# One routing pass over both sequences, and a longer lag of the down projections, in an attention and mixture-of-experts kernel on eight cores

## The chip, the cores and the metric

The kernel runs on one Trainium2 chip, as one program on its 8 cores. Each core works on two of the sixteen sequences, and the cores exchange nothing. The metric is the time on the device of the slowest core, in microseconds (us); lower is better. PE is TensorE (matrix products), DVE is VectorE, ACT is ScalarE, POOL is GpSimd, and SP is SyncE, whose queue issues nearly all transfers here.

## What is computed

Per sequence of 512 tokens of width 128, in float32:

```
xn  = layernorm(x)
q, k, v = xn @ Wq.T + bq, xn @ Wk.T + bk, xn @ Wv.T + bv        # 16 heads of 8
att = softmax(causal(q k / sqrt(8) + alibi)) v @ Wo.T + bo
s   = sigmoid(xn @ gate_w.T)                                    # 32 experts, 4 groups of 8
choice = s + gate_bias
groups = the 2 groups with the largest sum of their two best choices
top  = the 8 best choices in those groups
w    = 2.5 * s[top] / sum(s[top])
ffn  = sum over top of w * down_e(silu(gate_e(xn)) * up_e(xn))  # inner width 64
     + down_s(silu(gate_s(xn)) * up_s(xn))                      # shared, inner width 128
out  = x + att + ffn
```

## The kernel before

**Units.** The feed-forward part computes every expert for every token and multiplies by a weight that is zero for the experts not chosen. Two experts of inner width 64 make a pair of 128 rows; with the shared expert that is `UNITS` = 17 units a sequence, 34 in all (`ALL_UNITS`), numbered k; unit 0 and unit 17 are the shared expert. `project_unit(k)` on PE makes gate and up projections, three matmuls each (a product in three passes of rounded and remainder parts), into two of four PSUM banks that alternate. ACT's `gate(k)` applies silu into a slot of the ring `hidden` (17 slots of 512 columns), DVE's `hide(k)` multiplies by the up projection, POOL's `weigh(k)` multiplies by the routing weights of that pair, and PE's `down(k)` adds up the down projection in `sums_ps`. The gate projection of unit k waits for `gate(k - 2)`, its up projection for `hide(k - 2)`.

**Order.** No scheduler is at work. Each engine's program is written out as a loop over `STEPS` (from `schedule()`), and the tables of numbers in `program` say after which unit k each other piece of work stands on its engine: `XT1` and `LOGITS` (transposing the inputs of sequence 1, gate logits of each sequence), `ROUND_W_AT` (ACT rounds a chunk of expert weights), `NORMALISE_AT` (statistics, normalisation and remainder of sequence 1 on DVE), `ROUTING_AT` (the twelve pieces of a routing round on DVE), `SPREAD_AT` (transposing the routing weights, ACT's copy, SP's dump to DRAM), `QK_AT` and `VALUES_AT` (query, key and value projections on PE), `ROWS_AT` (SP copies the split keys and queries from `kq_split` into rows), `K_APART_AT`, `MAXIMA_AT`, `MAX_TURN_AT`, `Q_APART_AT` (preparation and row maxima of the first group of heads). `LAG` is the unit after which weighing begins in the tables, two units a step; `down` trails weighing by `DOWN_LAG` = 3 units. Engines wait for each other by semaphores alone, each in its own order.

**Routing.** A round is twelve pieces of small DVE operations, from `score_experts` to `weigh_experts`; `then()` makes DVE wait for its own last result. There is one round for each sequence. SP then writes the transposed weights to DRAM and reads them back spread over 64 partitions (`spread_weights`), two units a chunk, into a ring of four chunks that lies in `raw`, the buffer of the raw expert weights, which is free once POOL has split them (`split_w`).

**Attention.** Head groups n = 0 to 7 (4 heads each, 4 groups a sequence) go through maxima, scores, exponentials and products in a loop behind the units; the exponentials are kept in the slots of `hidden`. `project_values(b)` on PE waits until every earlier use of the two projection banks has been read. `round_qk(n)` on ACT reads those banks; for the keys of sequence 1 (n = 2) it first waits for all row copies of sequence 0, since it overwrites `kq_split`.

Of the kernel before, what the change touches and what calls it, by code (L numbers as in the profile page):

```python
# [44 lines left out]
LAG, END_LAG = 15, 2  # L45
HIDDEN_RING = 17
# [48 lines left out]
def program(nc, dram):  # L95
    with ExitStack() as outer:
# [37 lines left out]
        weights = hidden[:, 0:TILES * PER, :].rearrange("p (n j) s -> p n j s", n=TILES)  # L134


        with ExitStack() as inner:
# [13 lines left out]
            TG = TILES * N_GROUP  # L151
# [5 lines left out]
            group_score = early("group_score", [P, TILES, N_GROUP])  # L157
            beats = [early(f"beats{d}", [P, TILES, N_GROUP + d]) for d in (1, 2, 3)]
            net = [early(f"net{d}", [P, TILES, N_GROUP]) for d in (1, 2, 3)]
            group_on = early("group_on", [P, TILES, N_GROUP])  # L160
            top8 = early("top8", [P, TILES, TOP_K])
            w_sum = early("w_sum", [P, TILES])
# [36 lines left out]
        wt_out, spread_in = [sem(f"wt_out{b}") for b in range(B)], [sem(f"spread_in{n}") for n in range(SPREAD_RING)]  # L199
# [21 lines left out]
        LAST_ROUND = ALL_UNITS - HIDDEN_RING  # L221
# [12 lines left out]


        early = [(-1, 0, ("xt", 0)), (XT1, 0, ("xt", 1))] + [(k, 1, ("logits", b)) for b, k in enumerate(LOGITS)] + [(k, 2, ("wt", b)) for b, k in enumerate(SPREAD_AT)]
        MISC = [use for _, _, use in sorted(early)] + [("ffn", 0), ("max", 0)]
# [43 lines left out]
        def _(sp):  # L281
# [17 lines left out]
            def spread_weights(c):  # L299
# [5 lines left out]
                assert k >= SPREAD_AT[b]  # L305
# [15 lines left out]
            for k, weighing in STEPS:  # L321
                if k in SPREAD_AT:
# [4 lines left out]
                    if b == 0:  # L327

                        sp.wait_ge(w_split, 2 * len(W_CHUNKS))
                        for sent in range(SPREAD_RING):  # L330
                            spread_weights(sent)
# [27 lines left out]
        def _(pool):  # L359
# [36 lines left out]
            for c in range(1, len(W_CHUNKS)):  # L396
                split_w(c)
# [923 lines left out]
```

## Time and profile before

| | us |
|---|---|
| median of 3 timed runs | 199.29 |
| lowest, highest | 197.93, 213.86 |
| the profiled execution, its own time | 196.72 |
| its span on the slowest core (192.7 to 195.0 over the cores) | 195.0 |

| engine | busy us | share of the span | instructions |
|---|---|---|---|
| PE | 176.7 | 91% | 872 |
| DVE | 128.7 | 66% | 263 |
| POOL | 111.6 | 57% | 117 |
| ACT | 103.5 | 53% | 203 |

The times are of one execution on the core that took longest. A busy share is an average over stages: the units take the first 105 us, the attention loop the rest. In a timeline a row gives the start, the duration and the work, and in square brackets how long the engine had been idle before and whose work ended that. Ends of matmuls are modelled, so two neighbours overlap in the rows. A line such as L741 is a line of the kernel before.

### The profile page before, as it was taken

To read this page: it belongs to the slowest core of one execution; us is meant where nothing else is said; L and a number is where in the kernel's file an instruction comes from. 1 tells how busy PE (TensorE), PEld (TensorE's weight loads), DVE (VectorE), ACT (ScalarE), POOL (GpSimd) and SP (SyncE) were. 2 spreads that over 40 slices of the span, in tenths; PEclk is the share of its full clock that TensorE was granted. 3 is DMA by queue.
4 is the path that set the end of the run, shared out by engine and by line. 5 is a ranking of instruction groups with operands and counts; after the bars stand their busy time and mean duration, and the time that the engine had idled before them with its cause. 6 is when DMAs were issued, how large, how long until landed. Compare 5 with 4: busy or idle time off the path is not lost.

```text
span 195.0 us, 2726 instructions; the slowest of 8 cores (192.7 to 195.0 us)
## 1 busy us (share of the span) xinstructions
PE 176.7 (91%) x872; PEld 107.8 (55%) x872; DVE 128.7 (66%) x263; ACT 103.5 (53%) x203; POOL 111.6 (57%) x117
## 2 busy tenths in 40 slices
PE   5795878997999979999999999999998999998993
PEld 2274545864775646666666554646464557462442
DVE  1439999998533385354585299798888887885202
ACT  2385434563123241312355358787877876877860
POOL 3649411028942999972556717869695949534200
PEclk9998799999999999999999999999999999999999
DMA  4899500079989257992000003031301201000001
GB/s 116 213 300 219 169 2 0 30 208 235 235 201 241 69 174 197 211 219 62 0 0 3 0 0 73 10 63 21 74 6 37 49 0 54 5 0 0 0 3 54
DMA packets 11750, 17.32 MB, mean 89 GB/s; under 512 B 1976, under 2 KB 5432, under 8 KB 11576
## 3 DMA queue, kind: packets, MB, share of 16 engines
q1 hardware_dynamic: 11688, 16.63, 34.5%
q0 software_dynamic: 48, 0.52, 1.2%
q8 instruction: 7, 0.11, 0.2%
q14 instruction: 7, 0.06, 0.1%
HBM read 13.35 MB, written 0.66 MB: 72 GB/s over the span
## 4 chain that ended last, share of the span: by engine, by line
PE 63%; DVE 19%; ACT 7%; issue 4%; DMA 3%; SPq 2%; DVEq 0%; ACTq 0%
PE sums_ps L1006 14%; PE score_pair L1056 10%; DVE gate_up L763 7%; PE sums_ps L1083 6%; PE quad L1035 5%; PE quad L939 5%; PE quad L941 5%; PE quad L940 5%; ACT kq_rows L485 3%; DMA raw<-in_wu 3%; PE quad L1024 3%; PE misc_ps L935 2%; ACT hidden L562 2%; DVE hidden L741 2%; PE score_pair L1035 1%
## 5 line engine op out<-in xcount | busy, mean ns | idle before, releaser
L562 ACT ACTIVATE hidden<-score_pair 128x512 f32<-128x512 f32 x76 | 43.7, 597 | 18.8 <-PE score_pair L1056 16.6
L384 POOL TENSOR_TENSOR hidden<-hidden,raw 128x512 f32<-128x512 f32 x32 | 40.9, 1304 | 13.1 <-DVE hidden L741 10.6
L471 ACT ACTIVATE hidden<-quad 128x512 f32<-128x512 f32 x34 | 20.4, 600 | 50.5 <-PE quad L941 50.4
L741 DVE TENSOR_TENSOR hidden<-quad,hidden 128x512 f32<-128x512 f32 x34 | 23.3, 689 | 27.2 <-PE quad L941 23.9
L939 PE MATMUL quad<-xt_hi,gate_up 128*128 128x512 f32 x66 | 34.4, 521 | 6.0 <-DVE hidden L741 6.0
L786 DVE TENSOR_REDUCE parts<-quad 128x4 f32<-128x1024 f32 x28 | 33.9, 1222 | 8.0 <-PE quad L1035 7.7
L410 POOL TENSOR_TENSOR gate_up<-kq_rows,const 128x512 fp32r<-128x512 f32 x31 | 33.5, 1097 | 3.2 <-ACT kq_rows L485 3.2
L1056 PE MATMUL score_pair<-gate_up,kq_rows 120*128 120x512 f32 (+1 forms) x76 | 31.9, 452 | 3.0 <-DVE gate_up L763 2.7
L1006 PE MATMUL sums_ps<-hidden,wd 128*128 128x512 f32 x68 | 32.8, 592 | 0.0
L434 POOL TENSOR_SCALAR_AFFINE_SELECT hidden<-hidden 128x512 f32<-128x512 f32 x28 | 17.8, 634 | 21.7 <-ACT hidden L562 21.7
L941 PE MATMUL quad<-xt_lo,gate_up 128*128 128x512 f32 x66 | 26.6, 403 | 0.0
L940 PE MATMUL quad<-xt_hi,gate_up 128*128 128x512 f32 x66 | 26.5, 402 | 0.0
L1035 PE MATMUL quad<-gate_up,kq_rows 120*128 120x512 f32 x70 | 23.9, 409 | 0.1
L1056 PEld LDWEIGHTS score_pair<-gate_up,kq_rows 120*128 120x128 f32 (+1 forms) x76 | 13.9, 190 | 16.4 <-ACT hidden L562 6.8
L1083 PE MATMUL sums_ps<-hidden,values 128*32 128x256 f32 (+3 forms) x240 | 21.4, 437 | 0.4 <-ACT hidden L562 0.4
L763 DVE TENSOR_SCALAR gate_up<-kq_rows,const 128x512 fp32r<-128x512 f32 x22 | 19.5, 927 | 2.9 <-ACT kq_rows L485 2.5
L939 PEld LDWEIGHTS quad<-xt_hi,gate_up 128*128 128x128 f32 x66 | 12.7, 193 | 15.5 <-DVE hidden L741 9.3
L1006 PEld LDWEIGHTS sums_ps<-hidden,wd 128*128 128x128 f32 x68 | 12.6, 189 | 7.5 <-issue 4.9
L940 PEld LDWEIGHTS quad<-xt_hi,gate_up 128*128 128x128 f32 x66 | 12.8, 194 | 5.8 <-issue 4.1
L1035 PEld LDWEIGHTS quad<-gate_up,kq_rows 120*128 120x128 f32 x70 | 13.2, 190 | 3.3 <-issue 1.0
L374 POOL TENSOR_TENSOR gate_up<-raw,gate_up 128x512 fp32r<-128x512 f32 (+2 forms) x10 | 10.9, 1114 | 6.4 <-ACT gate_up L450 6.4
L941 PEld LDWEIGHTS quad<-xt_lo,gate_up 128*128 128x128 f32 x66 | 12.7, 192 | 3.0
(138 smaller groups left out, 200.7 us busy)
## 6 DMA issues: line engine op xcount, KB each, us to landing
raw<-wt_rows SPq DMA_DIRECT2D x32, 256.0 KB, 5.0
kq_rows<-kq_split SPq DMA_DIRECT2D x24, 128.0 KB, 3.1
wd<-in_wd SPq DMA_DIRECT2D x1, 1088.0 KB, 12.9
raw<-in_wg SPq DMA_DIRECT2D x3, 256.0 KB, 6.7
raw<-in_wu SPq DMA_DIRECT2D x3, 256.0 KB, 7.9
x_rows<-in_x SPq DMA_DIRECT2D x2, 256.0 KB, 4.8
kq_rows<-in_fixed POOLq DMA_DIRECT2D x1, 512.0 KB, 10.8
out<-result SPq DMA_DIRECT2D x1, 256.0 KB, 2.3
```

The lines of the kernel that those rows point to most:

```text
L384: pool.tensor_tensor(slot, slot, spread[:, c % SPREAD_RING, r % CHUNK, :], ALU.mult).then_inc(weighted, 1)
L410: pool.tensor_tensor(out[n % 2][:, j, :], rows[n % GROUPS].bitcast(F32), mask, ALU.mult).then_inc(done, 1)
L562: act.activation(weights[:, kb, :, qb * P:(qb + 1) * P], bank("score", n, p).rearrange("p (j q) -> p j q", j=PER), ACT.Exp).then_inc(score ...
L763: V.tensor_scalar(out[n % 2][:, j, :], rows[n % GROUPS].bitcast(F32), const[:, own + j:own + j + 1], None, ALU.mult).then_inc(done, 1)
L786: V.tensor_reduce(out[:, (4, 5, 3, None, 2)[r], :], ps.rearrange("p i (j k) -> p j i k", j=PER), AX.XY, ALU.max, negate=True).then_inc(don ...
L939: pe.matmul(out, lhs[0], rhs[0], start=True, stop=False)
L940: pe.matmul(out, lhs[1], rhs[0], start=False, stop=False)
L941: return pe.matmul(out, lhs[0], rhs[1], start=False, stop=True)
L1006: pe.matmul(ffn_ps[:, :], wd[:, tile(u)], hidden[:, k % HIDDEN_RING, :], start=u == 0, stop=u == UNITS - 1).then_inc(summed, 1)
L1035: last = pe.matmul(out.rearrange("p (j k) -> p j k", j=PER), q_rows[g][0:ROWS, tile(qb)], k_apart[n % 2][0:ROWS, :, tile(kb)], start=True, ...
L1056: last = pe.matmul(out.rearrange("p (j q) -> p j q", j=PER), k_rows[n % GROUPS][rows, tile(kb)], q_apart[n % 2][rows, :, tile(qb)], start= ...
L1083: last = pe.matmul(out[32 * j:32 * j + 32, (first - start) * P:(end - start) * P], values[:, b, at:at + 32], weights[:, kb, j, first * P:e ...
```

## The change

Routing is done in one round for both sequences, over eight token tiles instead of four, so each of its operations has twice the elements (MAX8 and MATCH_REPLACE8, one for each tile, are eight instead of four). It stands at units 7 to 17, where the two rounds stood at 0 to 8 and 12 to 20. Statistics, normalisation and remainder of sequence 1 move from units 8, 9, 11 to 1, 3, 6; its transposes from 11 to 5, its logits from 12 to 6. On POOL its `inverse_deviation` moves ahead of the splits of weight chunks 2 to 4. The weights of both sequences are transposed, copied and dumped together at unit 19 (before at 10 and 21). Weighing and down projections begin seven units later (`LAG` 22 for 15), the ring `hidden` has 24 slots for 17, and the exponentials take slots from its end. Values are projected at 20 and 22 in place of 17 and 18, and some of the first maxima, scores and the rounding of a weight chunk move by a place or more.

```diff
-LAG, END_LAG = 15, 2
-HIDDEN_RING = 17
+LAG, END_LAG = 22, 2
+HIDDEN_RING = 24
...
-        weights = hidden[:, 0:TILES * PER, :].rearrange("p (n j) s -> p n j s", n=TILES)
+        weights = [hidden[:, HIDDEN_RING - (n + 1) * PER:HIDDEN_RING - n * PER, :] for n in range(TILES)]
...
-            TG = TILES * N_GROUP
+            TG = ALL_TILES * N_GROUP
...
-        XT1, LOGITS, SPREAD_AT = 11, (0, 12), (10, 21)
-
-        ROUND_W_AT, ROUND_ATTENTION_AT = (1, 3, 4), 7
-        SPLIT_ATTENTION_AT, QK_AT, VALUES_AT, ROWS_AT = 10, ((12, 13), (19, 21)), (17, 18), (12, 13, 15, 18)
-
-        K_APART_AT, MAXIMA_AT, MAX_TURN_AT, Q_APART_AT = ((21, 22, 22, 22), (25, 29, 33, 31)), (23, 24, 25, 27, 28), 30, (31, 31, 30, 31)
-
-        MAXIMA_BEFORE, SCORES_BEFORE, EXPONENTIALS_BEFORE = (1, 2), (1, 4), (2, 2)
-
-        NORMALISE_AT = (8, 9, 11)
-        ROUTING_AT = ((0, 0, 1, 1, 3, 3, 4, 5, 6, 6, 7, 8), (12, 12, 12, 12, 12, 12, 12, 13, 13, 17, 19, 20))
...
+        XT1, LOGITS, SPREAD_AT = 5, (0, 6), 19
+
+        ROUND_W_AT, ROUND_ATTENTION_AT = (1, 2, 4), 7
+        SPLIT_ATTENTION_AT, QK_AT, VALUES_AT, ROWS_AT = 10, ((12, 13), (19, 21)), (20, 22), (12, 13, 15, 18)
+
+        K_APART_AT, MAXIMA_AT, MAX_TURN_AT, Q_APART_AT = ((21, 22, 22, 22), (25, 29, 33, 31)), (24, 25, 26, 27, 28), 30, (31, 31, 30, 31)
+
+        MAXIMA_BEFORE, SCORES_BEFORE, EXPONENTIALS_BEFORE = (1, 3), (6, 9), (2, 2)
+
+        NORMALISE_AT = (1, 3, 6)
+        ROUTING_AT = (7, 9, 10, 11, 12, 12, 13, 14, 15, 16, 17, 17)
...
-                if k in SPREAD_AT:
-                    b = SPREAD_AT.index(k)
-                    sp.wait_ge(misc_free, MISC_FREE["wt", b])
-                    sp.dma_start(dram["wt"][b].rearrange("e (t p) -> t e p", t=TILES), wt[:, b, :]).then_inc(wt_out[b], 16)
-                    sp.wait_ge(wt_out[b], 16)
...
+                if k == SPREAD_AT:
+                    sp.wait_ge(misc_free, MISC_FREE["wt", 0])
+                    for b in range(B):
+                        sp.dma_start(dram["wt"][b].rearrange("e (t p) -> t e p", t=TILES), wt[:, b, :]).then_inc(wt_out, 16)
+                    sp.wait_ge(wt_out, B * 16)
...
-            for c in range(1, len(W_CHUNKS)):
+            split_w(1)
+            inverse_deviation(1)
+            for c in range(2, len(W_CHUNKS)):
                 split_w(c)
-            inverse_deviation(1)
...
-                        act.wait_ge(summed, LAST_ROUND + (kb + 1) * PER)
+                        act.wait_ge(summed, HIDDEN_RING - kb * PER)
```

Three places show what stands where. First POOL, from the splits of the expert weights (`gate_up<-raw,gate_up`) to the first weighings (`hidden<-hidden,raw`), before:

```order
L374 TENSOR_TENSOR gate_up<-raw,gate_up 128x384 x2
L374 TENSOR_TENSOR gate_up<-raw,gate_up 128x512 x6
L367 TENSOR_TENSOR rstd<-var_eps,const 128x4
L389 TENSOR_TENSOR kq_split<-passing,kq_split 128x512 x2
L384 TENSOR_TENSOR hidden<-hidden,raw 128x512 x9
```

The same place of POOL in the changed kernel:

```order
L371 TENSOR_TENSOR gate_up<-raw,gate_up 128x384 x2
L364 TENSOR_TENSOR rstd<-var_eps,const 128x4
L371 TENSOR_TENSOR gate_up<-raw,gate_up 128x512 x6
L386 TENSOR_TENSOR kq_split<-passing,kq_split 128x512 x4
L381 TENSOR_TENSOR hidden<-hidden,raw 128x512 x32
```

The second `rstd` (`inverse_deviation(1)`) now stands ahead of six splits, and the 32 weighings stand in one piece behind all four splits of keys and queries.

Second DVE, from the first gated product (`hidden<-quad,hidden`, one for each unit) on, before:

```order
L741 TENSOR_TENSOR hidden<-quad,hidden 128x512
L668 TENSOR_SCALAR th<-th 128x128
L669 TENSOR_TENSOR choice<-th,gate_b 128x128
L673 TENSOR_TENSOR hi<-choice 128x64
L674 TENSOR_TENSOR lo<-choice 128x64
L741 TENSOR_TENSOR hidden<-quad,hidden 128x512
L677 TENSOR_TENSOR hi<-hi 128x32
```

The same place of DVE in the changed kernel:

```order
L739 TENSOR_TENSOR hidden<-quad,hidden 128x512 x2
L636 BN_STATS stats<-x_rows 128x6 x4
L639 BN_AGGR mean_var<-stats 128x2 x4
L641 TENSOR_SCALAR var_eps<-mean_var 128x4
L739 TENSOR_TENSOR hidden<-quad,hidden 128x512 x2
L650 TENSOR_SCALAR passing<-x_rows,mean_var,rstd 128x128 x4
L739 TENSOR_TENSOR hidden<-quad,hidden 128x512 x3
L654 TENSOR_TENSOR xt_lo<-xt_raw,xt_hi 128x512
L739 TENSOR_TENSOR hidden<-quad,hidden 128x512
L666 TENSOR_SCALAR th<-th 128x256
```

The statistics and the normalisation of sequence 1 stand where the first routing round stood, and routing begins after the eighth product.

Third SP's queue, from the first dump of routing weights (`wt_rows<-wt`) on; `raw<-wt_rows` are the spreads, `kq_rows<-kq_split` the row copies. Before:

```order
L325 DMA wt_rows<-wt 4x32x128
L308 DMA raw<-wt_rows 64x2x512 x8
L318 DMA kq_rows<-kq_split 32x1024
L318 DMA kq_rows<-kq_split 32x2x512 x2
L318 DMA kq_rows<-kq_split 32x1024
L318 DMA kq_rows<-kq_split 32x2x512 x2
L318 DMA kq_rows<-kq_split 32x1024
L318 DMA kq_rows<-kq_split 32x2x512 x2
L308 DMA raw<-wt_rows 64x2x512 x4
```

The same place of SP in the changed kernel:

```order
L316 DMA kq_rows<-kq_split 32x1024
L316 DMA kq_rows<-kq_split 32x2x512 x2
L316 DMA kq_rows<-kq_split 32x1024
L316 DMA kq_rows<-kq_split 32x2x512 x2
L316 DMA kq_rows<-kq_split 32x1024
L316 DMA kq_rows<-kq_split 32x2x512 x2
L316 DMA kq_rows<-kq_split 32x1024
L316 DMA kq_rows<-kq_split 32x2x512 x2
L323 DMA wt_rows<-wt 4x32x128 x2
L306 DMA raw<-wt_rows 64x2x512 x32
```

All twelve row copies of sequence 0 now stand ahead of both dumps and of every spread.

## Rows read from the trace of the kernel before

**Rows 1.** The page's slices: span in 40 equal parts, busy tenths, granted clock.
```profile
PE   5795878997999979999999999999998999998993
PEclk9998799999999999999999999999999999999999
```
**Rows 2.** Timeline of PE: start us, us, line, operation, tiles, count, idle before.
```profile
18.23 0.79 PE L939 MATMUL quad<-xt_hi,gate_up 128*128 128x512 f32 x1 [2.10 <-DVE hidden L741]
18.82 0.63 PE L940 MATMUL quad<-xt_hi,gate_up 128*128 128x512 f32 x1
19.25 0.63 PE L941 MATMUL quad<-xt_lo,gate_up 128*128 128x512 f32 x1
...
21.79 0.50 PE L939 MATMUL quad<-xt_hi,gate_up 128*128 128x512 f32 x1 [0.64 <-DVE hidden L741]
...
26.31 0.51 PE L939 MATMUL quad<-xt_hi,gate_up 128*128 128x512 f32 x1 [1.44 <-DVE hidden L741]
...
33.98 0.33 PE L960 MATMUL misc_ps<-const,w_row 128*128 128x128 f32 x1 [0.76 <-DVE w_row L735]
...
44.99 0.50 PE L939 MATMUL quad<-xt_hi,gate_up 128*128 128x512 f32 x1 [1.56 <-DVE hidden L741]
...
73.43 0.71 PE L1035 MATMUL score_pair<-gate_up,kq_rows 120*128 120x512 f32 x2 [1.37 <-DVE gate_up L763]
```
**Rows 3.** Timeline of PE: two units in a row, unit 14, last down projections.
```profile
28.52 0.39 PE L939 MATMUL quad<-xt_hi,gate_up 128*128 128x512 f32 x1
...
29.92 0.40 PE L939 MATMUL quad<-xt_hi,gate_up 128*128 128x512 f32 x1
...
41.16 0.39 PE L939 MATMUL quad<-xt_hi,gate_up 128*128 128x512 f32 x1
...
109.74 1.88 PE L1006 MATMUL sums_ps<-hidden,wd 128*128 128x512 f32 x4
```
**Rows 4.** Timeline of DVE: `pair_off` of either round, and places of the second.
```profile
14.90 1.32 DVE L673 TENSOR_TENSOR hi<-choice 128x64 f32<-128x64 f32 x1
...
39.06 0.29 DVE L669 TENSOR_TENSOR choice<-th,gate_b 128x128 f32<-128x128 f32 x1
39.38 0.22 DVE L673 TENSOR_TENSOR hi<-choice 128x64 f32<-128x64 f32 x1
...
41.98 1.23 DVE L701 TENSOR_TENSOR net<-net 128x16 f32<-128x16 f32 x1
...
45.91 0.18 DVE L719 MATCH_REPLACE8 taken<-top,in_groups 128x32 f32<-128x32 f32 x1
```
**Rows 5.** Timeline of POOL: splits, `inverse_deviation(1)`, nine weighings.
```profile
14.85 4.99 POOL L374 TENSOR_TENSOR gate_up<-raw,gate_up 128x512 fp32r<-128x512 f32 x4 [1.51 <-ACT gate_up L450]
...
33.19 1.04 POOL L367 TENSOR_TENSOR rstd<-var_eps,const 128x4 f32<-128x4 f32 x1 [8.29 <-DVE var_eps L643]
...
74.27 11.19 POOL L384 TENSOR_TENSOR hidden<-hidden,raw 128x512 f32<-128x512 f32 x9
```
**Rows 6.** Queries by line: ns min/median/max, first and last start, of `normalise` and `set_apart`.
```profile
L652 DVE TENSOR_SCALAR passing<-x_rows,mean_var,rstd x8: 340/342/748, 7.0 to 35.2; 128x128 f32<-128x128 f32 x8
...
L763 DVE TENSOR_SCALAR gate_up<-kq_rows,const x22: 473/910/1539, 65.7 to 179.8; 128x512 fp32r<-128x512 f32 x22
```
**Rows 7.** Timeline of SP's queue: dump, spreads, row copies; us are those of issuing.
```profile
34.63 0.70 SPq L325 DMA_DIRECT2D wt_rows<-wt  x1
37.23 5.22 SPq L308 DMA_DIRECT2D raw<-wt_rows  x8
45.98 5.79 SPq L318 DMA_DIRECT2D kq_rows<-kq_split  x9
```
**Rows 8.** Landing times: of all row copies (line 318), and of the spreads (median).
```profile
DMA to landing us min/median/max: 2.3/3.1/6.2
...
raw<-wt_rows SPq DMA_DIRECT2D x32, 256.0 KB, 5.0
```
**Rows 9.** Timeline of ACT: the key projection of sequence 1 is read (`round_qk(2)`).
```profile
62.18 0.69 ACT L511 ACTIVATE passing<-score_pair,bk 128x512 f32<-128x512 f32 x1 [0.35 <-DMA kq_rows<-kq_split]
```

More of the change, by code:

```diff
@@ L711, in best_experts, with take_experts @@
-            def best_experts(b):
-                for i in range(TILES):
-                    last = V.max(top8[:, i, :], in_groups[:, b * TILES + i, :])
+                then(V.tensor_tensor(grp(in_groups), grp(choice), on, ALU.mult))
+                then(V.tensor_scalar(in_groups[:, :, :], in_groups[:, :, :], 0.0, None, ALU.add))
+            def best_experts():
+                for i in range(ALL_TILES):
+                    last = V.max(top8[:, i, :], in_groups[:, i, :])
                 then(last)
-            def take_experts(b):
+            def take_experts():
@@ L717, in take_experts @@
                 V.memset(spare[:, :], 0.0)
-                for i in range(TILES):
-                    last = V.match_replace(taken[:, b * TILES + i, :], top8[:, i, :], in_groups[:, b * TILES + i, :], NEVER)
+                for i in range(ALL_TILES):
+                    last = V.match_replace(taken[:, i, :], top8[:, i, :], in_groups[:, i, :], NEVER)
                 then(last)
-            def mark_experts(b):
-                rows = taken[:, of(b), :]
-                then(V.tensor_tensor(rows, rows, in_groups[:, of(b), :], ALU.not_equal))
-                then(V.tensor_tensor(rows, rows, th[:, of(b), :], ALU.mult))
@@ L727, in sum_weights, with mark_experts, weigh_experts @@
-            def sum_weights(b):
-                rows = taken[:, of(b), :]
+            def mark_experts():
+                rows = taken[:, :, :]
+                then(V.tensor_tensor(rows, rows, in_groups[:, :, :], ALU.not_equal))
+                then(V.tensor_tensor(rows, rows, th[:, :, :], ALU.mult))
+            def sum_weights():
+                rows = taken[:, :, :]
                 then(V.tensor_reduce(w_sum[:, :], rows, AX.X, ALU.add))
-            def weigh_experts(b):
+            def weigh_experts():
@@ L849, in _ @@
             beside = [(SPLIT_ATTENTION_AT, split_attention, None)] + list(zip(NORMALISE_AT, (variance, normalise, split_inputs), (1, 1, 1)))
-            beside += [(k, piece, b) for b in range(B) for k, piece in zip(ROUTING_AT[b], pieces)]
+            routing = list(zip(ROUTING_AT, pieces))
             for k, weighing in STEPS:
@@ L866, in _ @@
                         piece(b)
+                for at, piece in routing:
+                    if at == k:
+                        piece()
                 for j in range(PER):
@@ L955, in logits, with transpose_weights @@
                 last.then_inc(misc_full, 1)
[L957 to L960 removed]
+            def transpose_weights():
+                pe.wait_ge(has_w_row, 1)
+                take_misc("wt", 0)
+                for b in range(B):
+                    last = pe.transpose(misc_ps[:, b * P:(b + 1) * P], w_row[:, of(b), :].rearrange("p t e -> p (t e)"), ident)
+                last.then_inc(misc_full, 1)
             def transpose_ffn(b):
@@ L1082, in multiply @@
                         at = (kb * HEADS + g * PER + j) * (DH + 1)
-                        last = pe.matmul(out[32 * j:32 * j + 32, (first - start) * P:(end - start) * P], values[:, b, at:at + 32], weights[:, kb, j, first * P:end * P],
+                        last = pe.matmul(out[32 * j:32 * j + 32, (first - start) * P:(end - start) * P], values[:, b, at:at + 32], weights[kb][:, j, first * P:end * P],
                                          start=kb == 0, stop=kb == end - 1)
@@ L1143, in _ @@
                     logits(LOGITS.index(k))
[L1144 to L1145 removed]
+                if k == SPREAD_AT:
+                    transpose_weights()
                 for b in range(B):
```

81 lines of the change are left out of this document (35 added, 46 removed).

## The prediction

> **What bounds the kernel now.** I read the page's slices first. TensorE (PE) stands at 9 tenths or more from the eleventh slice (49 us) nearly to the end (three slices of 7 or 8), and its granted clock is full there; the clock is lowest in slices 4 and 5, 15 to 24 us [rows 1]. So after 49 us the kernel is PE work, and an edit can gain there only by removing PE work, of which this change removes none. What can move is the head of the program. The timeline of PE shows its holes there [rows 2]: 2.10, 0.64, 1.44, 0.76, 1.56 and, at 73 us, 1.37 us. All six end with VectorE (DVE): a gated product, the routing weights or a key row came late. These gaps run to a modelled end: the matmuls are 0.39 us long but start 0.23 apart, and the first after a hole takes 0.1 more. So each costs PE some 0.25 more than printed: 7.9 + 6 x 0.25 = 9.4. After the 2.10 hole six matmuls start 0.43 apart and not 0.23 [rows 2]: PE ran at its lower level, 6 x 0.2 = 1.2. With small holes of about 1 us in all, PE loses **11.6 us** up to its last down projections (from 109.74, 1.88 with the modelled end) [rows 3].
>
> Why DVE is late at 15 to 26 us: `pair_off` takes 1.32 us for a 64 element operation that takes 0.22 at 39 us [rows 4]. At 14.85 GpSimd (POOL) starts four splits back to back [rows 5]; at 39 it is idle. An operation of DVE with two SBUF inputs waits for the POOL operation that runs. The products (one input in PSUM) keep 0.69.
>
> **The change, part by part.**
>
> *Routing once, from unit 7.* The second round's first nine pieces but one operation took DVE from 39.06 to 46.09, with one product (0.6) and one blocked operation (1.0 too long) in between [rows 4]: 5.4. The rest (one operation before, six after, 0.2 to 0.3 each) brings it to about 7. 64 more elements add 0.07 (0.29 against 0.22) [rows 4], so twice the elements add 0.13 to each of seven 128 element operations, 1.2 in all with the smaller ones, and eight MAX8 and MATCH_REPLACE8 in place of four add 1.2: about 9.5 us, once, where two rounds were 14 plus some 6 of blocked time. With products of 11 units (6.7) and `split_attention` (0.5) DVE has 16.7 us to do in units 7 to 17, PE 11 x 1.40 [rows 3] plus two query/key projections of 0.7 = 16.8. PE may wait 0 to 1.5 us near units 16 to 19; what it waits is taken back from the row stall below, so I count it there.
>
> *Statistics, normalisation and split of sequence 1 at units 1, 3, 6.* On POOL the second `inverse_deviation` now stands before splits 2 to 4. It needs the variance, which DVE ends after product 1 (14.9) and 1.4 us of statistics: 16.4. With 1.04 us for itself and 2.5 for two 512 splits [rows 5] chunk 2 is ready at 19.9, where two splits from 14.85 made it 17.4. PE, no longer held by routing, wants unit 5 at 18.1: **1.9 us** lost. `normalise(1)` then runs under six back-to-back splits. The nearest rows: this line took 0.34 us and once, as a split began, 0.75; the key row products of line 763 took 0.47 at the shortest and up to 1.54, median 0.91, often with POOL at work [rows 6]. Bounds: not blocked, 4 operations in 1.1 us, ready at 19.2, no loss; blocked each time, 4 x 1.2 (a split is 1.25), ready at 22.7, while PE wants to transpose at 21.4: 1.3. I take **1.3**, as the one blocked row is of this very line.
>
> That row, 0.75 against 0.34, is blocking by a POOL operation that read SBUF. The Trainium skill, page "SBUF — State Buffer", section "SBUF: two separate sides", has DVE and GpSimd share one port pair as an exclusive lock, for DVE operations in a two-port mode or with two SBUF inputs; the second to start blocks fully. [...]
>
> *Row copies, weight dump, values.* Start of unit 14 to first row issue took 41.16 to 45.98, 4.8 us [rows 3, 7]: this chain (gate, `round_qk(1)`, `split_qk(1)`) keeps its places. SP now issues all 12 row copies in one go, 0.64 each [rows 7], so the last starts 7.1 later and lands 2.3 to 3.1 after [rows 8]. `round_qk(2)` at unit 20 waits for all of them (it overwrites `kq_split`); it ended its own wait on this DMA at 62.18 and took 0.69 [rows 9]. `project_values(0)` moved from unit 17 to 20, that is behind `project_qk(1, 0)`, and waits for that bank to be read. So its start is 4.8 + 7.1 + 2.7 + 0.7 = 15.3 us after that of unit 14 (14.9 to 15.7), while PE has only 7 x 1.40 + 0.8 = 10.6 to do. Loss, with the routing waits in it: **4.7 us** (4.3 to 5.1). ScalarE stands in the same wait, behind it gate 21. Before, values came at 17 and 18 and nothing on PE needed the rows so soon. `project_values(1)` behind `project_qk(1, 1)` waits for one gate and one read more: **0.6**.
>
> *Lower level of the clock.* The 2.10 hole was followed by it, the holes of 1.44 and 1.56 were not [rows 2]. The hole of 1.9 may, that of 3 to 5 us probably will: between 0 and 2 x 1.3. I take one, **1.3**.
>
> *Lag 22, ring 24.* Downs start at unit 24, fifteen stay for after the loop (six before); their number and price (two in 1.9 us at most, four matmuls) stay [rows 3]. POOL needs 32 x 1.25 = 40 us for weighing (nine took 11.19) [rows 5]. The dump queues behind the rows on SP: issue to first spread took 2.6 [rows 7], one more issue 0.65, spread landing 5.0 [rows 8]; with the rows' 12 x 0.64 = 7.7 that gives 4.8 + 7.7 + 3.3 + 0.6 + 5 = 21.4 us after unit 14. PE needs product 1 weighed at step 25, about 25.4 us after unit 14 (15.3, four units 5.6, a projection 0.7, values 1.8, the wait of 0.6, first down and maxima 1.4). POOL ends `split_qk(3)` at 22.2, so it weighs product 1 until 23.5, and stays ahead: 1.25 a unit against the 1.5 or more that PE takes for a down with half a projection. It is done at 22.2 + 40 = 62; PE has 9.5 units (13.3), 33 downs (29) and small work (5.5) after 25.4 and wants the last at 72. Cost **0**; if that cover goes, see the rival. The hole of 1.37 at 73 us goes too, since key rows are now two units ahead of the first maxima. After the downs the attention loop has the same orders on all engines, so its 84 us stay.
>
> **Sum.** Losses of after: 1.9 + 1.3 + 4.7 + 0.6 + 1.3 = 9.8, against 11.6 now: 1.8 us gained. The profiled execution took 196.72 (span 195.0 and 1.7 around it), so 194.9. The three timed runs have a median of 199.29, 2.6 above it (the lowest is 197.93): on that scale **197.5**. With the bounds, losses run from 1.9 + 0 + 4.3 + 0.6 + 0 = 6.8 to 1.9 + 1.3 + 5.1 + 0.6 + 2.6 = 11.5: a gain of 0.1 to 4.8, 194.5 to 199.2.
>
> **Rivals.**
> A, forecast: the DVE holes go and the row wait at unit 20 takes their place. 197.5.
> B, faster: the row copies cost less when no spreads are in flight beside them. If SP issues them at 0.45 us, the wait is 12 x 0.2 = 2.4 shorter, and the shorter hole keeps the clock up, 1.3; with `normalise(1)` not blocked, 1.3, it is 5 us more: 192.5. For: those nine issues stood beside eight spreads; against: they took 0.64 each, and the eight spreads, issued first, 0.65 each [rows 7], so the pace looks like SP's own.
> C, slower: the weighing stream becomes the bound. A chunk is two units' weights, 512 KB; POOL takes 2.5 us for it, and the transfers need 205 GB/s to keep up. All 16 chunks now run in one stretch of 40 us that ends some 10 us early. It decides from 2.5 + 10/16 = 3.1 us a chunk; at 3.5 (150 GB/s) it ends 16 us later, 6 behind PE: 197.5 + 6 = 203.5. Against: nine weighings in 11.19 us, fed without a wait [rows 5].
> D, the merged routing does not matter: its savings lie in DVE time that nobody waits for, and the losses come out at their upper bounds: no change, 199.3. For: my bounds leave only 0.1 us of gain at that end.
>
> **How the numbers follow.** A 0.45, B 0.2, C 0.15, D 0.2. About 2% (4 us) is what a measurement here can tell from no change. Faster by more: B and the lower sixth of A: 0.28. Slower: most of C, 0.12. Within: 0.6. The range reaches over A and D to B's 192.5 and short of C's 203.5: 192.5 to 201.5; A's own is 194.5 to 199.2.
>
> **What would show it.** Right: on PE, a hole before `wv` matmuls at unit 20 of 2.5 to 5 us, released by ScalarE, whose `passing<-score_pair` waited for the `kq_rows` DMA; one of about 2 before unit 5 ended by POOL's split; `passing<-x_rows` at 0.7 to 1.3 us each; routing operations at their short durations; POOL's 32 weighings nearly gapless, ending before 104; last down projection at 108 to 110 us. Wrong: rows landed before unit 20 ends (B); PE waits at down projections for POOL (C); an attention stretch of other than 84 us.

## The result, and the profile after

The changed kernel takes **211.54 us** (median of 4 runs, 209.29 to 213.24); the kernel before, on the same chip, 198.66. The ratio is **1.0624** (95% interval 1.0482 to 1.0765): slower, where 197.5 and no change to speak of was forecast. A few executions of every kernel fall into a slower state; the medians here hold all of them, the ratios only the others. The profiled execution took 210.69, with a span of 208.7 (before 195.0).

The page's slices (in 40 equal parts; busy tenths, granted clock) answer to [rows 1]; POOL's and DVE's busy tenths stand with them.

```profile
PE   6786899998489999902999999999999999999893
DVE  2337757996157445999264108879797888786312
POOL 3538700220209999997356131687787868652300
PEclk9999589999799999985699999999999999999999
```

PE is as full as before from slice 12 on but for one place: slices 18 and 19 (89 to 99 us) are nearly empty. DVE shows 9 there, and POOL has stood at 9 for six slices (13 to 18). The timelines of the three engines around it (start us, us, engine, line, operation, tiles, count, idle before):

```profile
83.65 13.63 DVE L793 TENSOR_TENSOR parts<-parts 128x8 f32<-128x8 f32 x1
97.31 0.17 DVE L799 CAST max_cols<-parts 128x16 fp32r<-128x16 f32 x1
97.52 0.18 DVE L801 TENSOR_TENSOR max_cols<-parts,max_cols 128x16 f32<-128x16 f32 x1
```
```profile
63.70 33.56 POOL L381 TENSOR_TENSOR hidden<-hidden,raw 128x512 f32<-128x512 f32 x27
98.38 2.67 POOL L381 TENSOR_TENSOR hidden<-hidden,raw 128x512 f32<-128x512 f32 x2 [1.12 <-DVE hidden L739]
```
```profile
88.12 0.40 PE L942 MATMUL quad<-xt_lo,gate_up 128*128 128x512 f32 x1
97.75 0.48 PE L1049 MATMUL misc_ps<-const,max_cols 128*128 128x128 f32 x1 [9.24 <-DVE max_cols L801]
98.02 3.62 PE L1009 MATMUL sums_ps<-hidden,wd 128*128 128x512 f32 x4
```

Line 793 is the first of three tiny operations of `split_maxima(0)`: a minimum over 8 elements per partition. It took 13.63 us. POOL had weighed products back to back since 63.70, and the minimum ended when POOL stopped, at 97.26, after 27 of them. POOL stopped only because products had run out, and they had run out because the gated product of unit 29 was queued on DVE behind the minimum. PE ran out of work at 88.5 and waited 9.24 us for `max_cols`. So it is on every core: the minimum takes 13.59 to 13.65 us on all eight, and PE waits 9.2 or 9.3 for it. How the same line fares elsewhere, and in the kernel before (the query by line of the changed kernel: ns min/median/max, first and last start; then the timeline row of before):

```profile
L793 DVE TENSOR_TENSOR parts<-parts x8: 156/156/13632, 83.6 to 190.6; 128x8 f32<-128x8 f32 x8
```
```profile
94.33 0.17 DVE L795 TENSOR_TENSOR parts<-parts 128x8 f32<-128x8 f32 x1
```

The stretches of 5 us (start:end, PE busy, granted clock, DMA share, GB/s) show the lost time and the clock behind it:

```profile
85.00:90.00 5.00, 3.52 (x12) 1.00 0.86 213
90.00:95.00 5.00, 0.00 (x0) 0.74 0.87 212
95.00:100.00 5.00, 2.25 (x4) 0.50 0.49 125
100.00:105.00 5.00, 5.00 (x13) 0.74 0.00 0
```

The head of the program went much as forecast. The PE rows in the first fence answer to [rows 2], the last of them to [rows 3]; the second and third fence show what DVE and ScalarE did there ([rows 6] and [rows 9]):

```profile
20.05 0.50 PE L940 MATMUL quad<-xt_hi,gate_up 128*128 128x512 f32 x1 [1.87 <-POOL gate_up L371]
...
23.85 0.47 PE L948 MATMUL misc_ps<-const,passing 128*128 128x128 f32 x1 [0.74 <-DVE passing L650]
...
54.84 2.05 PE L1022 MATMUL score_pair<-wv,xt_raw 128*128 128x128 f32 x8 [3.16 <-ACT passing L509]
...
61.71 1.13 PE L1022 MATMUL score_pair<-wv,xt_raw 128*128 128x128 f32 x8 [0.66 <-ACT passing L509]
...
120.08 5.31 PE L1009 MATMUL sums_ps<-hidden,wd 128*128 128x512 f32 x12
```
```profile
18.92 4.87 DVE L650 TENSOR_SCALAR passing<-x_rows,mean_var,rstd 128x128 f32<-128x128 f32 x4
```
```profile
54.01 0.69 ACT L509 ACTIVATE passing<-score_pair,bk 128x512 f32<-128x512 f32 x1 [2.40 <-DMA kq_rows<-kq_split]
```

The last down projections end at 125.4 where they ended at 111.6 [rows 3]: 13.8 us later, and the span is 13.7 longer. So the whole loss lies ahead of the attention loop.

### The profile page after: what moved, and what is told of

It reads as the page before. It is cut to its first block, busy times and chain, and to the rows that moved or that the text cites. A ratio compares the mean times of both kernels' runs of the same rounds, so it can differ in the third digit from the quotient of the medians.

```text
span 208.7 us, 2682 instructions; the slowest of 8 cores (204.9 to 208.7 us)
## 1 busy us (share of the span) xinstructions
PE 181.2 (87%) x872; PEld 111.6 (53%) x872; DVE 132.0 (63%) x231; ACT 103.3 (50%) x202; POOL 111.7 (54%) x117
## 4 chain that ended last, share of the span: by engine, by line
PE 59%; DVE 16%; ACT 8%; DMA 6%; SPq 6%; issue 3%; POOL 1%; ACTq 0%; DVEq 0%
PE sums_ps L1009 13%; PE score_pair L1059 9%; DVE parts L793 7%; PE sums_ps L1086 6%; PE quad L1038 5%; DVE gate_up L761 5%; DMA raw<-in_wu 5%; PE quad L940 4%; PE quad L941 4%; PE quad L942 4%; SPq L316 3%; ACT kq_rows L483 3%; PE quad L1027 2%; DVE passing L650 2%; PE misc_ps L936 2%
## 5 line engine op out<-in xcount | busy, mean ns | idle before, releaser
L381 POOL TENSOR_TENSOR hidden<-hidden,raw 128x512 f32<-128x512 f32 x32 | 40.2, 1287 | 8.4 <-DVE hidden L739 8.4
L940 PE MATMUL quad<-xt_hi,gate_up 128*128 128x512 f32 x66 | 32.9, 498 | 3.0 <-POOL gate_up L371 1.9
L1009 PE MATMUL sums_ps<-hidden,wd 128*128 128x512 f32 x68 | 33.5, 620 | 0.0
L942 PE MATMUL quad<-xt_lo,gate_up 128*128 128x512 f32 x66 | 27.4, 415 | 0.0
L941 PE MATMUL quad<-xt_hi,gate_up 128*128 128x512 f32 x66 | 27.3, 414 | 0.0
L386 POOL TENSOR_TENSOR kq_split<-passing,kq_split 128x512 fp32r<-128x512 f32 x4 | 5.5, 1381 | 33.3 <-ACT kq_split L511 33.3
L761 DVE TENSOR_SCALAR gate_up<-kq_rows,const 128x512 fp32r<-128x512 f32 x22 | 17.3, 827 | 3.0 <-ACT kq_rows L483 2.4
L1009 PEld LDWEIGHTS sums_ps<-hidden,wd 128*128 128x128 f32 x68 | 13.3, 199 | 10.4 <-issue 8.9
L940 PEld LDWEIGHTS quad<-xt_hi,gate_up 128*128 128x128 f32 x66 | 13.4, 204 | 10.1 <-POOL gate_up L371 3.5
L941 PEld LDWEIGHTS quad<-xt_hi,gate_up 128*128 128x128 f32 x66 | 13.3, 202 | 4.8 <-issue 2.7
```

The lines of the kernel that those rows point to most:

```text
L381: pool.tensor_tensor(slot, slot, spread[:, c % SPREAD_RING, r % CHUNK, :], ALU.mult).then_inc(weighted, 1)
L761: V.tensor_scalar(out[n % 2][:, j, :], rows[n % GROUPS].bitcast(F32), const[:, own + j:own + j + 1], None, ALU.mult).then_inc(done, 1)
L940: pe.matmul(out, lhs[0], rhs[0], start=True, stop=False)
L941: pe.matmul(out, lhs[1], rhs[0], start=False, stop=False)
L942: return pe.matmul(out, lhs[0], rhs[1], start=False, stop=True)
L1009: pe.matmul(ffn_ps[:, :], wd[:, tile(u)], hidden[:, k % HIDDEN_RING, :], start=u == 0, stop=u == UNITS - 1).then_inc(summed, 1)
```

## The experiments

All times are beside runs of the kernel before on the same chip (medians 197.86 to 198.88).

**1. Is it the moment at which DVE asks?** Theory S: an operation of DVE that needs the port shared with POOL waits for as long as POOL has work queued. Theory P: only a request that falls on the seam between two POOL operations loses. The edit puts `hide(29)` ahead of `split_maxima(0)`:

```
-                if k - 1 == MAXIMA_AT[-1]:
-                    split_maxima(0)
                 hide(k)
+                if k - 1 == MAXIMA_AT[-1]:
+                    split_maxima(0)
```

> The changed kernel, with one edit: on DVE the product of unit 29 stands ahead of split_maxima(0), so the 8 element operation parts<-parts is asked for about 0.65 us later than the 83.65 us of the changed kernel. Theory S (starved: a DVE operation with two SBUF inputs gets no turn while POOL has its next weighing ready, whenever it asks): it is still blocked for 10 us or more, until POOL runs out of products; PE waits about as long for max_cols; time within 2 us of the changed kernel. Theory P (the moment: only an operation that asks just as one weighing ends and the next begins is passed over): blocked for one weighing, at most 1.3 us, PE's wait of 9.2 us goes and the time falls by 9 us or more.

211.94 us, ratio 1.07 (1.0588 to 1.0811). In its trace (core 0) DVE asks in the 19th product and gets the port after the 28th:

```profile
84.01 12.45 DVE L793 TENSOR_TENSOR parts<-parts 128x8 f32<-128x8 f32 x1
```
```profile
61.65 34.78 POOL L381 TENSOR_TENSOR hidden<-hidden,raw 128x512 f32<-128x512 f32 x28
```

On core 0 the request comes at a seam again (22.36 us into products of 1.242), so this trace alone does not part the theories. On cores 4 to 7 it comes 22.8 to 22.9 us in, that is in the middle of the 19th product, and is held 11.9 us just the same (core 4; POOL's run starts at 63.62 there):

```profile
86.52 11.91 DVE L793 TENSOR_TENSOR parts<-parts 128x8 f32<-128x8 f32 x1
```

So P falls. With unit 29 ahead there was one more product to weigh, and POOL took that one too.

**2. A pause of POOL.** POOL waits, ahead of the weighing of unit 19 (its 18th, as units 0 and 1 are not weighed), until the split of the maxima is done:

```
+                if k == 19:
+                    pool.wait_ge(max_split, 1)
                 pool.wait_ge(hidden_full, k + 1)
```

> The changed kernel, with one wait added: POOL waits for the split maxima (max_split) before it weighs unit 19, the weighing that follows the one that runs when DVE asks. Both theories: parts<-parts takes at most 1.4 us, POOL idles about 0.6 us, PE's wait of 9.2 us for max_cols goes and with it the low clock after it: 9.2 + 1 to 2.5, so 199 to 202 us where the changed kernel has 211.5. Rival R (the port is not the cause, but a semaphore or a transfer): the operation stays long or another wait of 9 us appears, time as the changed kernel's.

200.48 us, ratio 1.0145 (1.006 to 1.0229): **some 10 to 11 us less than the changed kernel, by one wait added to an engine** (11.1 by the medians, 9.5 by the two ratios). The minimum takes 0.74 us here and at most 1.38 on any core, POOL's pause is 0.52 us long, and on no core does PE wait for `max_cols` any more:

```profile
84.21 0.74 DVE L795 TENSOR_TENSOR parts<-parts 128x8 f32<-128x8 f32 x1
```
```profile
63.66 21.27 POOL L383 TENSOR_TENSOR hidden<-hidden,raw 128x512 f32<-128x512 f32 x17
85.45 19.37 POOL L383 TENSOR_TENSOR hidden<-hidden,raw 128x512 f32<-128x512 f32 x15 [0.52 <-DVE max_cols L803]
```

**3. The dose.** The same wait five products later, ahead of unit 24.

> As e2_gap, but POOL's wait for max_split stands before the weighing of unit 24, five weighings later than in e2_gap. Theory S (DVE gets no turn while POOL has its next weighing ready): parts<-parts is blocked from about 84 us until POOL comes to its wait after 22 weighings, 5 to 7 us, then the three operations run at 0.2 us each; PE waits 1 to 2 us for max_cols, time 202 to 204 us. Theory H (the one wait changes something else, the place does not matter): blocked at most 1.3 us, 200.5 us.

206.46 us, ratio 1.0355 (1.0277 to 1.0432); dearer than the 202 to 204 expected, but between the two as theory S wants. PE waits 3.1 us for `max_cols`. The minimum lasts to the pause, 7.52 or 7.53 us on every core:

```profile
84.05 7.52 DVE L795 TENSOR_TENSOR parts<-parts 128x8 f32<-128x8 f32 x1
```
```profile
64.10 27.45 POOL L383 TENSOR_TENSOR hidden<-hidden,raw 128x512 f32<-128x512 f32 x22
```

**4. Which part of the change?** The kernel before, routing in two rounds, with the lag and the ring alone changed (and what goes with them: the order of the maxima and scores, the slots of the exponentials, and the first maxima ahead of the first output in the bank `misc_ps`, all as in the changed kernel):

```
-LAG, END_LAG = 15, 2
-HIDDEN_RING = 17
+LAG, END_LAG = 22, 2
+HIDDEN_RING = 24
...
-        MAXIMA_BEFORE, SCORES_BEFORE, EXPONENTIALS_BEFORE = (1, 2), (1, 4), (2, 2)
+        MAXIMA_BEFORE, SCORES_BEFORE, EXPONENTIALS_BEFORE = (1, 3), (6, 9), (2, 2)
```

> The kernel before, with only the lag (15 to 22), the ring (17 to 24 slots), the slots of the exponentials and the places of the first maxima and scores that go with them; routing stays in two rounds. SP sends the fifth chunk of spreads only at step 23, so POOL has a backlog here too when unit 29's maxima are split. Theory S: parts<-parts of the first group is blocked 4 to 9 us, time 200 to 206 us. If the lag alone is harmless and only the merged, later routing makes the backlog: not blocked more than 1.3 us, 197 to 200 us.

212.45 us, ratio 1.0644 (1.0585 to 1.0703): the whole loss without the merged routing, and more than the 200 to 206 expected. PE waits 9.0 us for `max_cols`, behind a run of 27 products as in the changed kernel, although the spreads stand at 10 and 21 here.

```profile
86.59 13.36 DVE L794 TENSOR_TENSOR parts<-parts 128x8 f32<-128x8 f32 x1
```

In the kernel before POOL's longest run of products was shorter, and the split of the maxima came at 94.33, when POOL waited for DVE product by product:

```profile
71.44 14.02 POOL L384 TENSOR_TENSOR hidden<-hidden,raw 128x512 f32<-128x512 f32 x11
...
93.07 1.28 POOL L384 TENSOR_TENSOR hidden<-hidden,raw 128x512 f32<-128x512 f32 x1 [2.79 <-DVE hidden L741]
```

**5. The row wait apart.** The version of experiment 2, with the value projections at units 17 and 18 again:

```
-((12, 13), (19, 21)), (20, 22),
+((12, 13), (19, 21)), (17, 18),
```

> As e2_gap, and the value projections back at units 17 and 18 (in the changed kernel 20 and 22). The row wait of 3.2 us at unit 20 and the 0.66 at unit 22 on PE should go, with the low clock after the first (about 1.3 us): 4 to 5 us below e2_gap if nothing else stands behind it. If ACT, which waits for the row copies itself ahead of its gate 21, holds PE at unit 22 instead, the gain is 1 us or less.

197.93 us, ratio 0.9976 (0.9935 to 1.0018): 2.5 less than experiment 2, not 4 to 5. The 3.5 us that PE waited for the row copies are gone, but a new wait stands at the same place, as DVE is at the end of its routing:

```profile
50.56 1.13 PE L1024 MATMUL score_pair<-wv,xt_raw 128*128 128x128 f32 x8 [2.42 <-DVE values L759]
```

It also puts a limit to theory S. Here POOL had to wait for spreads at 71.7, so DVE asked in its 9th to 11th product since, and each time waited for one product at most:

```profile
82.60 0.32 DVE L795 TENSOR_TENSOR parts<-parts 128x8 f32<-128x8 f32 x1
82.96 1.23 DVE L801 CAST max_cols<-parts 128x16 fp32r<-128x16 f32 x1
84.22 1.20 DVE L803 TENSOR_TENSOR max_cols<-parts,max_cols 128x16 f32<-128x16 f32 x1
```
```profile
71.72 33.06 POOL L383 TENSOR_TENSOR hidden<-hidden,raw 128x512 f32<-128x512 f32 x26 [0.31 <-DMA raw<-wt_rows]
```

**6. The port by itself, short chains.** A kernel of its own: POOL multiplies eight 128x512 tiles in a row, and DVE asks in between.

> A kernel of its own that computes nothing of the reference: 55 trials, each with a chain of 8 in-place 128x512 multiplications on POOL, all ready at once, and one DVE operation asked for during it, after a delay of 0 to 1.3 us made of copies out of PSUM. Five kinds of DVE operation: the min of 8 elements as in split_maxima, a product of 128 elements, a cast of 16, a tensor_scalar of 512 columns, one of 128 with two scalars. Theory S: kinds with two SBUF inputs wait for the end of the chain at every delay (up to 7 us), the others for one operation. Theory P: each kind waits for the running operation only (up to 1.25 us), but for the delays that end at a boundary, where it waits for the whole chain.

All 55 requests waited for the running POOL operation alone (1.58 us at most, their own time in it), at every moment tried. So theory S as first put does not hold for short chains, and P does not hold at all.

**7. Long chains.** The same with 24 operations, asked after 2, 8, 14 and 20, behind a PSUM reduction of 1.22 us.

> A kernel of its own as m1_port, that computes nothing of the reference: 16 trials, each with 24 ready in-place multiplications on POOL; DVE asks after 2, 8, 14 or 20 of them, right behind a maximum of 1024 columns out of PSUM as in the kernel. Four kinds: min of 8 elements, product of 128, cast of 16, tensor_scalar with two scalars. If a long run of ready operations on POOL is what starves DVE, the min of 8 elements waits for the end of the chain (27 us after 2, 20 after 8, 12 after 14, 5 after 20). If it is something else in the kernel, each waits for one operation, at most 1.3 us, as in m1_port.

After 2 and 8 one operation; after 14 and 20 all that is left of the chain, and all four kinds of DVE operation alike, on every core (two of the kinds, after 14):

```profile
91.83 10.93 DVE L77 TENSOR_TENSOR parts<-parts 128x8 f32<-128x8 f32 x1
...
448.54 10.99 DVE L87 TENSOR_SCALAR c<-a,col 128x128 f32<-128x128 f32 x1
```

**8 to 10. Where it turns.** Three more of this kind. The core of them, with the chain and the moments of asking varied:

```
TRIALS = [(chain, length, asks), ...]
...
                    if i == 10 and chain == "pause10":
                        pool.wait_ge(paused, PAUSES.index(n) + 1)
                    pool.tensor_tensor(slots[:, i, 0:w], slots[:, i, 0:w], factor[:, 0:w], ALU.mult).then_inc(chained, 1)
```

> A kernel of its own, which computes nothing of the reference: POOL multiplies 128x512 f32 tiles back to back (about 1.17 us each), and DVE asks once in it for an 8-element minimum (0.156 us alone). In the last run of this kind it waited for one operation after 2 or 8 of 24, and for the rest of the chain after 14 or 20. Here DVE asks (1) after 9 to 14 of 24; (2) after 8, 12, 16, 20, 24 of 32 operations of half the columns; (3) after 2, 8, 11, 14 of 24, without semaphore waits ahead of POOL's operations; (4) after 14, 18, 22 of 24, where POOL pauses once ahead of its 11th for a semaphore of DVE's; (5) after 14, 18 of 24, with an 8-element memset on POOL there instead. Theory A (the number of operations without a pause counts, 11 to 15): (1) turns from 1.3 us to the rest of the chain (11 to 13 us) at one of its asks and stays so; (2) turns at the same number, so after 16 waits for 16 operations, about 10 us; (4) one operation each. Theory B (POOL's busy time counts, 13 to 17 us): (1) as A, (2) not starved after 8 to 20 (12 us at 0.6 each), from 24 on or never. Theory C (it comes from waits already met, so that POOL's queue runs ahead): (3) never starves, or from the first ask on. If (4) is starved after 14 and 18, a pause does not start the count anew. (5): the memset is an operation like others, so starved after 14 and 18.

> A kernel of its own, as the last: POOL multiplies tiles back to back, DVE asks in it for the 8-element minimum. The last two runs: asked after 14 of 24 operations of 512 columns it waited for one (the 15th), with a 1.22 us reduction in between (so in the 16th) for all the rest; with 256 columns after 12 for one, after 16 for all; with a pause ahead of the 11th, after 22 for one. So the count theory puts the turn at the 16th operation since POOL's last pause. Here: (1) 512 columns, 24 operations, after 14, 15, 16: one operation (1.2 us), then the rest (about 9 operations, 11 us), then the rest (10). If after 15 and 16 are still one operation, it was the reduction on DVE ahead of the asking one that mattered, not the count. (2) 128 columns, 32 operations, after 12, 14, 15, 16: one, one, the rest, the rest: if the turn depended on POOL's busy time (15 us and more) none of these would be starved. (3) 32 operations with a pause ahead of the 11th, after 23, 24, 25, 26: if a pause starts the count anew, one, one, the rest (6 or 7 operations, about 8 us), the rest; if a pause instead ends it for good, one each. (4) 24 operations, DVE asks after 8 and 20; 8, 14 and 20; 8, 12, 16 and 20: the first asks wait for one. If an operation that DVE gets in starts the count anew, the later ones wait for one too; if not, after 20 (and 16) it waits for the rest.

> A kernel of its own, as the last two: POOL multiplies tiles back to back, DVE asks in it for the 8-element minimum. What they showed: with 512 columns the turn from one operation to all the rest lies at the 16th operation since POOL's pause; with 128 columns DVE was starved already in the 13th (5.1 us after the start), with 256 it was served in the 13th (8.3 us) and starved in the 17th. And an ask that is served defers the turn by a little only: asked after 8 and 20 the second was starved, after 8, 14 and 20 the third, after 8, 12, 16 and 20 none. Here: (1) 128 columns, after 2, 4, 6, 8, 10 of 32. If an ask must wait until POOL's queue behind it has run dry whenever the operations are short, all are starved (13 to 9 us); if there is a turn by count that is only earlier for short ones, the first are served in 0.4 us and the turn shows between 4 and 12. (2) 256 columns, after 13, 14, 15, and 384 columns after 14, 15: with the count of 16 one, one, the rest; one, the rest; a turn earlier for 256 than for 384 and 512 would say that the count depends on the length. (3) 512 columns, after 8 and then 15, 16, 17 or 18; 2 and 17; 12 and 17: if a served ask takes two operations off the count, the second ask is served after 15 and 16 and starved after 17 and 18 and in both others; if its place counts, (12, 17) differs from (2, 17).

The fence is from the second of them, core 0 (start and duration of the minimum). POOL's chains there start at 17.48, 47.16 and 76.82, so the first two rows are asked in the 15th and 16th operation of 1.22 us; the last two are asked 14 and 15 operations after a pause of 0.37 us ahead of the 11th:

```profile
34.63 1.21 DVE L89 TENSOR_TENSOR parts<-parts 128x8 f32<-128x8 f32 x1 [17.33 <-POOL slots L68]
...
65.60 10.90 DVE L89 TENSOR_TENSOR parts<-parts 128x8 f32<-128x8 f32 x1 [18.52 <-POOL slots L68]
...
230.63 1.14 DVE L89 TENSOR_TENSOR parts<-parts 128x8 f32<-128x8 f32 x1 [17.39 <-POOL slots L68]
...
271.69 8.46 DVE L89 TENSOR_TENSOR parts<-parts 128x8 f32<-128x8 f32 x1 [18.62 <-POOL slots L68]
```

On this core a request is served next up to the 15th operation since POOL's last pause, and **from the 16th on it waits until POOL stops.** A pause starts the count anew.

The eight cores do not agree everywhere, and that changes the picture. From the 16th operation on, a first request was held on all eight cores and at every width tried (512, 384, 256 and 128 columns). In the 15th most were served: held were 2 cores of 8 at 512 columns (none in another execution), 1 at 384, 2 at 256 and 2 at 128 columns, and 2 in the chain with a memset described below. In the 14th 2 cores at 256 columns and 1 behind a pause were held, in the 13th 1 at 128 columns, before the 13th none. On core 3 of the same execution the first row is the same request in the 15th operation of 512 columns, held this time; the other two are asked in the 15th and the 16th operation of 128 columns, 0.41 us each:

```profile
34.62 12.19 DVE L89 TENSOR_TENSOR parts<-parts 128x8 f32<-128x8 f32 x1 [17.33 <-POOL slots L68]
...
125.93 0.33 DVE L89 TENSOR_TENSOR parts<-parts 128x8 f32<-128x8 f32 x1 [5.98 <-POOL slots L68]
139.89 6.91 DVE L89 TENSOR_TENSOR parts<-parts 128x8 f32<-128x8 f32 x1 [6.39 <-POOL slots L68]
```

Theory B (busy time) falls: the 16th operation of 128 columns starts some 6 us after the chain, that of 512 columns 18 us after it, and both are held. What makes a core hold a request one to three operations early is not known. Theory C (it comes from waits that POOL finds already met) stays open: without them every request up to the 15th operation, the last moment tried, was served, but with them most were too. An 8-element memset in the chain is no pause (starved in the 19th on every core). A served request does not start the count anew: after 8 and again after 15, 16, 17 or 18 the second was starved. Yet after 12 and 17, and after 8, 12, 16 and 20, all were served, and after 8, 14 and 20 the last was not, on every core: in these chains a request was served late when the last grant lay four or five operations back, and held when it lay six or more back. Why it is so stays open.

**11, 12. Towards a better kernel.** First the version of experiment 5 with values at 16 and 18 and `split_w(2)` ahead of `inverse_deviation(1)` on POOL:

> e3_gap_values, with two more edits: on POOL the split of weight chunk 2 stands ahead of inverse_deviation(1) again (in the changed kernel behind it), and the value projections stand at units 16 and 18. The wait of 1.9 us before unit 5 should go; normalise(1) starts 1 us later and takes 4.9 us as before, so PE waits for it about 2 us longer at its transposes: no gain from the first edit, 0 to 2 us from the second. 196 to 198 us, not clear of the kernel before. If the order of POOL is all that the head costs, 194 to 196.

198.97 us, ratio 0.9985 (0.9937 to 1.0034), where 196 to 198 was expected: against experiment 5 PE's wait for the split (1.9) went and that for the values fell from 2.4 to 0.5, but the transposes waited 2.5 in all (2.0 there) and the first down 1.6 for POOL (0.7 there). Then with values at 16 and 18 alone:

> The changed kernel with the pause of POOL ahead of its 19th product and the value projections at units 16 and 18 (instead of 17 and 18, and of 20 and 22 as changed). The version with 17 and 18 took 197.9 us, 1.0 times the kernel before; what was left in it was a PE wait of 2.4 us for the first projection's copy on DVE at 48 us, and behind it some 5 us at a lower granted clock. In the version with 16 and 18 and another order of the splits that wait was gone, but the transposes waited 2.5 us instead. Expected here: the 2.4 us wait is gone or under 1.5 us, the rest as in the version with 17 and 18: 195 to 197 us, 0.985 to 0.995. Rival: the second projection's copy, or POOL's start (which depends on the same rows), is late in its place: 197 to 199 us, no difference. POOL stays in its first 16 operations when the split of the scores asks, so no starvation in either.

**197.43 us, ratio 0.99 (0.9833 to 0.9967)**: a percent below the kernel before by the ratio, whose interval leaves 1 out, though the medians of all executions lie only 0.4 us apart (197.43 and 197.86), and 14 us below the changed kernel. On core 1 of its trace the value wait is 0.5. It was expected that nothing would be starved here, and two rows say otherwise. On core 1 POOL ran without a pause from 63.35, so the minimum was asked for in the 14th product, at its very start, and was given the port only at the pause put in, two products on:

```profile
79.51 2.50 DVE L795 TENSOR_TENSOR parts<-parts 128x8 f32<-128x8 f32 x1
```
```profile
63.35 18.63 POOL L383 TENSOR_TENSOR hidden<-hidden,raw 128x512 f32<-128x512 f32 x15 [1.46 <-DMA raw<-wt_rows]
```

On core 6, the slowest of that execution, the stall came back in another place. POOL had waited for spreads at 69.1, so it came to its new wait only after DVE had met it, and made no pause. The next operation of DVE from SBUF, the first key row of `set_apart`, was asked for in the 13th product and took 12.79 us; the gated product behind it left PE without work for 5.57:

```profile
85.03 12.79 DVE L763 TENSOR_SCALAR gate_up<-kq_rows,const 128x512 fp32r<-128x512 f32 x1 [0.58 <-ACT kq_rows L485]
```
```profile
69.10 28.45 POOL L383 TENSOR_TENSOR hidden<-hidden,raw 128x512 f32<-128x512 f32 x23 [1.03 <-DMA raw<-wt_rows]
```
```profile
98.48 0.79 PE L942 MATMUL quad<-xt_hi,gate_up 128*128 128x512 f32 x1 [5.57 <-DVE hidden L741]
```

That core's span is 200.2 us, those of the others 190.5 to 197.5, and the execution took 202.15. Here DVE had last been served three products earlier, so the rule of four or five found in the chains does not carry over to the kernel.

## Why the prediction was wrong

**The step that failed is "Lag 22, ring 24 ... Cost 0".** It asked whether POOL's 32 weighings would be fed and done in time, and they were: 27 without a gap, at 1.24 each. It did not ask what a POOL that never pauses does to DVE. With the weighing placed behind unit 22, POOL finds its products waiting and takes all but the last few in one run (the same 27 in experiment 4, so it is the lag and not the later spreads), and `split_maxima(0)` falls into its 17th. The prediction priced the shared port at one POOL operation per blocked operation, which the head of the program bore out (`normalise(1)`, 4 in 4.87 us); at that price the three tiny operations would have taken under 4 us, and PE came to wait for them only 4.9 us after the first was due (83.65 to 88.5). In place of 0 the step cost 9.2 us of PE wait and the lower clock behind it, **some 10 to 11 us** by experiment 2. Experiments 3 and 4 show it from two more sides: with the pause moved later the loss comes back in part, and lag and ring alone bring the full loss. (The terms of this step also add up to 25.4 + 13.3 + 29 + 5.5 = 73.2, where the prediction has PE want the last product at 72; nothing hangs on the difference.)

The Trainium skill, page "SBUF — State Buffer", section "SBUF: two separate sides", which the prediction drew on, says that the second engine to start is blocked until the first finishes. The rows here agree for requests early in a run of POOL (1.2 us each) and disagree for those late in one (13.63, 12.45, 7.52 us): there what must finish is the run, not the operation.

The other steps:

- *Unit 5 waits for its split*, 1.9: measured 1.87, by POOL. Right.
- *`normalise(1)` blocked each time*: right on DVE (4.87 for 4). PE's wait was 0.74, not 1.3.
- *Routing once, hidden behind units 7 to 17*: right; PE waited 0.36 for a product and 0.48 for the weights.
- *The row wait*, 4.7 with the routing waits in it, and 0.6: measured 3.16 + 0.36 + 0.48 = 4.0, just under its range, and 0.66, by ScalarE behind the `kq_rows` DMA. Right in place and releaser. But taking it away (experiment 5) gave 2.5, since DVE was late right behind it.
- *Lower clock*, one stretch, 1.3: mis-sized. There were two stretches, one behind the unit-5 hole and one behind the row wait:

```profile
20.00:25.00 5.00, 4.21 (x13) 0.57 0.51 164
25.00:30.00 5.00, 5.00 (x22) 0.75 0.00 0
...
55.00:60.00 5.00, 5.00 (x20) 0.68 0.59 129
```

Against full speed that is up to 2.2 + 1.2 + 1.6 = 5.0 us (of the first, 0.8 fell on an idle PE), where the kernel before lost up to 1.7 by the same reckoning (0.82 and 0.84 from 15 to 25). This is the likely rest of the 3 us by which experiment 2 stays above the forecast of 197.5; no run tried it apart.
- *The attention loop keeps its 84 us*: right, 208.7 - 125.4 = 83.3 (before 195.0 - 111.6 = 83.4).
- *Rival C*, slower, had POOL's stream as its subject, but for a reason that did not come true: transfers too slow to feed it. They kept up (212 GB/s from 90 to 95 us), and the run was gapless. The loss came from the stream being well fed.
- *Rival B*'s 192.5 and D's "no change": without the starved operation the kernel is 1.5% above the one before with the pause alone, and 1% below it, by the ratio, with the values placed better. For the rest of the change D's "does not matter" was nearest.

## What to carry to other kernels

When an edit makes POOL's queue denser (later inputs, a longer lag, a deeper ring), look for each DVE operation that works from SBUF alone within the dense run, however small, and for what is queued behind it. If it falls after a dozen or so POOL operations without a pause, price it at the rest of the run, not at one operation. A wait placed in POOL's queue just behind the point where DVE asks cost half a microsecond here and took 10 to 11 us off. It makes a pause only if POOL gets there before DVE has met it: where POOL was late it made none, and a later request was starved. And read every core: the slowest one alone showed a turn that depended on the width, the eight together show that it does not.

## What was not expected of the hardware

- A DVE operation of 0.156 us waited 13.63 us for the shared port, and a POOL pause of 0.52 us was enough to let three in.
- From the 16th back-to-back POOL operation on, a first request was held on all 8 cores at all four widths; from the 13th to the 15th it was on a few of them. In the kernel a request at the start of the 14th was held for two products, to the pause (core 1 of experiment 12), and on core 4 one in the 11th since a pause of 0.17 us for 3.48 us, to the pause as well, so a pause that short may not start the count anew. This was not told apart.
- Operations with one SBUF input are held as those with two are: a 16-element CAST and a TENSOR_SCALAR with two per-partition operands were starved just the same (10.94 and 10.99 us).
